# Routing products as units of the shared bank, and another order of stages in a one-core attention and mixture-of-experts layer

**Profile.** The page is one execution under the profiler, slowest core; times in us unless marked ns, Lnnn a source line. Parts: engine busy times, 40 slices in busy tenths (PEclk is TensorE's granted clock), DMA queues, the critical chain, the costliest instruction groups (busy, mean ns, idle before and its releaser), DMA issues.

```text
span 1182.4 us, 19689 instructions
## 1 busy us (share of the span) xinstructions
PE 1043.6 (88%) x6424; PEld 826.8 (70%) x6424; DVE 732.6 (62%) x2231; ACT 778.1 (66%) x1984; POOL 447.2 (38%) x732
## 2 busy tenths in 40 slices
PE   4999999999999999999999999999997967666865
PEld 3777787777677767686778677767785747666754
DVE  4765656665666566756675666476657684444464
ACT  4887877767776777767776777587766753344321
POOL 3433323235323532344224332442243133443673
PEclk9999999999999999999999999999998978999986
DMA  5511112112111211112111111111111712444344
GB/s 196 161 36 37 37 37 55 36 37 67 42 36 37 62 47 36 36 46 60 40 30 52 45 39 34 54 54 36 37 55 53 215 63 73 143 142 134 117 138 129
DMA packets 41924, 82.35 MB, mean 70 GB/s; under 512 B 5664, under 2 KB 21856, under 8 KB 41824
## 3 DMA queue, kind: packets, MB, share of 16 engines
q1 hardware_dynamic: 37216, 68.51, 20.5%
q0 software_dynamic: 4608, 12.59, 3.4%
HBM read 24.95 MB, written 22.54 MB: 40 GB/s over the span
## 4 chain that ended last, share of the span: by engine, by line
PE 53%; DVE 15%; POOL 10%; ACT 8%; issue 6%; DMA 6%; SPq 1%; POOLq 0%; DVEq 0%
PE aux_bank L1160 13%; PE kq_bank L1160 12%; PE z_bank L1246 9%; PE sc_bank L1214 7%; PE pt_bank L1228 7%; DVE s_sb L812 5%; POOL v_sb L516 4%; DMA xnT<-grouped_x 3%; POOL grouped_x L453 3%; POOL s_sb L438 3%; ACT pt_sb L586 2%; ACT s_sb L574 2%; DMA grouped_x<-xn,index 2%; DVE q_stk L801 2%; PE z_bank L1160 1%
## 5 line engine op out<-in xcount | busy, mean ns | idle before, releaser
L438 POOL TENSOR_SCALAR s_sb<-s_sb,row_inv 128x512 f32<-128x512 f32 x488 | 255.9, 542 | 548.8 <-DVE row_inv L821 546.0
L574 ACT ACTIVATE s_sb<-s_sb,neg_max 128x512 f32<-128x512 f32 (+3 forms) x512 | 282.5, 556 | 29.4 <-DVE neg_max L812 27.7
L812 DVE CUSTOM_DVE_ANT_0 s_sb<-sc_bank,mask 128x512 f32<-128x512 f32 (+3 forms) x512 | 220.5, 487 | 96.7 <-PE sc_bank L1214 96.2
L1160 PE MATMUL kq_bank<-xnT,w_split 128*128 128x512 f32 x816 | 227.6, 415 | 9.4 <-DVE w_split L734 3.7
L586 ACT ACTIVATE pt_sb<-pt_bank 128x512 f32<-128x512 f32 (+1 forms) x384 | 198.9, 518 | 39.9 <-PE pt_bank L1228 39.1
L1228 PE MATMUL pt_bank<-ident,s_sb 128*128 128x128 f32 x1280 | 190.1, 280 | 37.7 <-ACT pt_sb L586 30.1
L1160 PEld LDWEIGHTS kq_bank<-xnT,w_split 128*128 128x128 f32 x816 | 147.8, 194 | 67.1 <-issue 32.1
L1214 PEld LDWEIGHTS sc_bank<-k_dup,q_stk 128*128 128x128 f32 x1024 | 172.8, 190 | 23.0 <-issue 1.4
L1228 PEld LDWEIGHTS pt_bank<-ident,s_sb 128*128 128x128 f32 x1280 | 140.5, 141 | 58.5 <-issue 41.9
L1214 PE MATMUL sc_bank<-k_dup,q_stk 128*128 128x512 f32 (+3 forms) x1024 | 178.0, 316 | 0.0
L1246 PE MATMUL z_bank<-pt_sb,v_sb 128*64 128x512 f32 (+3 forms) x1024 | 170.7, 455 | 0.0
(11 more groups left out here) (180 smaller groups left out, 1109.8 us busy)
## 6 DMA issues: line engine op xcount, KB each, us to landing
k_dup<-k_dup SPq DMA_DIRECT2D x128, 256.0 KB
xnT<-grouped_x SPq DMA_DIRECT2D x31, 256.0 KB, 2.7
grouped_y<-pt_sb SPq DMA_DIRECT2D x31, 256.0 KB, 2.0
x_sb<-x SPq DMA_DIRECT2D x8, 512.0 KB, 7.5
y<-x_sb SPq DMA_DIRECT2D x8, 512.0 KB, 3.4
v_sb<-w SPq DMA_DIRECT2D x8, 256.0 KB, 3.7
grouped_x<-mask SPq DMA_DIRECT2D x8, 256.0 KB, 2.7
grouped_x<-mask SPq DMA_DIRECT2D x1, 1792.0 KB, 8.7
```

Source lines behind the costliest of these rows:

```text
L438: last = pool.tensor_scalar(s, s, row_inv[:, head % 2, t:t + 1], 1.0, ALU.mult, ALU.mult)
L574: act.activation(s, s, ACT.Exp, bias=neg_max[:, head % 2, t:t + 1], scale=-1.0, accum_out=row_sum[:, head % 2, t:t + 1]).then_inc(exp_done, 1)
L812: dve.tensor_tensor_reduce(out=s_sb[:, head % 2, S_AT[t]:S_AT[t] + n], in0=sc_bank[unit][:, at:at + n], in1=mask[:, SEQ - n:SEQ], scale=-S ...
L1160: last = pe.matmul(out_ap, s, v, start=(n == 0), stop=(n == len(terms) - 1))
```

**Starting point.**

| what | value |
|---|---|
| time, median of 3 | 1188.65 us (1188.53 to 1189.07) |
| the profiled execution | 1184.49 us |
| its span in the trace | 1182.4 us |
| PE busy | 1043.6 us (88%) |
| ACT busy | 778.1 us (66%) |
| DVE busy | 732.6 us (62%) |
| POOL busy | 447.2 us (38%) |
| mean granted clock of TensorE | 0.964 of full speed |

**Reference program.**

```python
x = x + attention(layernorm(x))          # 16 heads of 64, causal, softmax
xt = layernorm(x).reshape(-1, 256)
gates = softmax(xt @ gate_w)              # 8 experts
topk_g, topk_i = top_k(gates, 2)
tok_w = topk_g.sum(-1)
sel = (topk_i[:, :, None] == arange(8)).any(1)
h = gelu(einsum('nd,edh->enh', xt, w1) + b1)     # 256 -> 128
y = einsum('enh,ehd->end', h, w2) + b2           # 128 -> 256
x = x + einsum('end,ne,n->nd', y, sel, tok_w)
```

**Modification.**

- The places of batches 0 to 5 and all logits become units of `aux_bank`, at head 1 and head 14; `scores` no longer waits for them. `select` stays in head 1 but runs ahead of the reciprocals.
- The 8 scatters of a batch are issued at `h` 2, 3 and 4 (three, three and two), where they were four each at `h` 4 and 5; statistics of the next batch move from `h` 0 to 3.
- In the SP queue, the load of block j + 4 stands ahead of the store of block j.
- The split of w2 and b2 into parts goes from behind the last head to its last two heads (ACT) and ahead of the blocks (POOL); both first blocks are transposed, and the first is sent up, before the last head's transposes.
- The gate of batch 6, and the statistics, the norm, the transposes and the logits of batch 7, go among the blocks; of these, the parts of batch 7's transposed norm now lie in `zT`. The combines of batches 3 to 5 come later in the dense stage.

The diff, cut to its core (other places only rename buffers and semaphores, or drop calls of what moved):

```diff
@@ -57,6 +57,7 @@
     V1_AT, V0_AT = (1, 4, 5, 6), (9, 14, 15, NH)
     O1_AT, O0_AT = (2, 3), (10, 11)
     XNT_AT, MXT_AT = (7, 8), (12, 13)
+    PLACES_AT, LOGITS_IN = 1, 14
     def units_of(b, h):
@@ -64,6 +65,8 @@
         if b > 0 and h == V0_AT[3] - NH:
             units.append(("v0", b, 3))
         units += [("v1", b, t) for t in range(NT) if h == V1_AT[t]]
+        if 0 <= b - 2 < NS and h == PLACES_AT:
+            units.append(("places", b - 2, 0))
         if b > 0:
             units += [("o1", b - 1, u) for u in range(2) if h == O1_AT[u]]
             units += [("mxt", b - 1, u) for u in range(NC) if h == MXT_AT[u]]
@@ -71,6 +74,8 @@
             units += [("xnt", b + 1, u) for u in range(NC) if h == XNT_AT[u]]
             units += [("v0", b + 1, t) for t in range(NT - 1) if h == V0_AT[t]]
         units += [("o0", b, u) for u in range(2) if h == O0_AT[u]]
+        if b > 0 and h == LOGITS_IN:
+            units.append(("logits", b - 1, 0))
         return units
     def units_before(b, h):
@@ -84,6 +89,7 @@
         for h in range(NH):
             aux_order += units_of(b, h)
     aux_order += [("o1", NB - 1, u) for u in range(2)] + [("mxt", NB - 1, u) for u in range(NC)]
+    aux_order.append(("logits", NB - 1, 0))
     aux_at = {unit: n for n, unit in enumerate(aux_order)}
     split_at = {unit: n for n, unit in enumerate(u for u in aux_order if u[0] in ("xnt", "mxt"))}
...
@@ -221,13 +228,12 @@
         up_bank = [kq_bank, pt_bank[0]]
         mask_bank = [pt_bank[1], z_bank]
         y_bank = sc_bank[0:2]
-        route_bank = sc_bank[2]
+        selT_bank = aux_bank
         xgT_bank = sc_bank[0:2]
-        hg_bank = [kq_bank[:, 0:GB], z_bank[:, 0:GB]]
+        hg_bank = [kq_bank[:, 0:GB], sc_bank[2][:, 0:GB]]
         yg_bank = pt_bank
-
-        logit_part = sc_bank[1][:, 384:448]
-        place_part = sc_bank[2][:, 384:424].rearrange("p (t e) -> p t e", e=NE)
+        logit_part = aux_bank[:, 0:2 * NE * NT]
+        place_part = aux_bank[:, 0:NE * (NT + 1)].rearrange("p (t e) -> p t e", e=NE)
         d_x0, d_x1, d_x = sem("d_x0"), sem("d_x1"), sem("d_x")
         d_w = [sem(f"d_attn_w{i}") for i in range(4)]
...
@@ -272,14 +276,23 @@
         selT_made, selT_ready = sem("selT_made"), sem("selT_ready")
-        XNT_EXPERTS = [1, 2]
-        LOGITS_AT, GATES_AT, SELECT_AT, SELT_AT = 3, 5, 6, 7
-
-        COMBINE_AT = {(0, 3): 0, (0, 6): 1, (1, 0): 2, (1, 2): 3, (1, 4): 4, (1, 6): 5}
+        SELT_IN, STATS_IN, RSQRT_IN, NORM_IN, MXT_IN, LOGITS_BESIDE = 5, 2, 4, (7, 8, 9, 10), (13, 15), 18
+        GATES_AT, SELECT_AT, SELT_AT = 0, 1, 3
+
+        COMBINE_AT = {(0, 3): 0, (0, 6): 1, (1, 0): 2, (1, 3): 3, (1, 6): 4, (1, 7): 5}
+
+        SENT = list(itertools.product(range(NT), range(2)))
+        SENT_IN = {2: SENT[0:3], 3: SENT[3:6], 4: SENT[6:8]}
         def divides_on_pool(b, h):
             return not (b == 0 and h < 2) and not (b == NB - 1 and h >= 12)
+
+        def unit_parts(unit):
+
+            if unit[0:2] == ("mxt", NB - 1):
+                return xmT
+            return xnT[:, parts_buffer(unit)]
         def z_used(p, b):
@@ -360,21 +373,21 @@
             sp.wait_ge(kq_ready, 2 * NPAIR * NB)
             for j in range(NXG):
                 load_block(j)
-            sp.wait_ge(zero_set, 1)
-            for t in range(NT):
-                sp.dma_start(b2_raw[32 * t:32 * t + NE, :], b2).then_inc(d_b2, 16)
             sp.wait_ge(moe_w_lo, 1)
             for a in range(NT):
                 sp.dma_start(w1_raw[:, a, :].rearrange("p (e d) -> p e d", e=2),
                              w2[2 * a:2 * a + 2].rearrange("e p d -> p e d")).then_inc(d_w2, 16)
-            sp.wait_ge(moe_w_lo, 3)
+            sp.wait_ge(zero_set, 1)
+            for t in range(NT):
+                sp.dma_start(b2_raw[32 * t:32 * t + NE, :], b2).then_inc(d_b2, 16)
+            sp.wait_ge(moe_w_lo, 2)
             for t in range(NT):
                 sp.dma_start(b2s[0][32 * t + NE:32 * t + 2 * NE, :].bitcast(F32),
                              b2s[1][32 * t:32 * t + NE, :].bitcast(F32)).then_inc(d_b2lo, 16)
             for j in range(NBLK):
-                store_block(j)
                 if j + NXG < NBLK:
                     load_block(j + NXG)
+                store_block(j)
             def store_result(b):
                 sp.dma_start(out[b].rearrange("(t p) d -> p t d", p=P),
@@ -444,14 +457,13 @@
                                    w_part(i, 0).rearrange("p (c f) -> p c f", c=2).bitcast(F32), ALU.subtract)\
                     .then_inc(vo_lo, 1)
-            def scatter(r, tiles):
-
-                if tiles[0] == 0:
+            def scatter(r, sent):
+
+                if sent[0] == SENT[0]:
                     pool.wait_ge(route_step, routed(r, SLOTS))
-                for t in tiles:
-                    for k in range(2):
-                        pool.indirect_dma_start(xs, bass.IndirectOffsetOnAxis(ap=index[:, r, t, k:k + 1], axis=0),
-                                                xn[:, t, :], None).then_inc(d_scatter, 16)
+                for t, k in sent:
+                    pool.indirect_dma_start(xs, bass.IndirectOffsetOnAxis(ap=index[:, r, t, k:k + 1], axis=0),
+                                            xn[:, t, :], None).then_inc(d_scatter, 16)
             rsqrt(0)
             weight_lo(2)
@@ -460,52 +472,59 @@
                 for h in range(NH):
                     if divides_on_pool(b, h):
                         divide(b * NH + h)
-                    if h == 0 and b < NB - 1:
+                    if h == 5 and b < NB - 1:
                         rsqrt(b + 1)
                     if h == 6 and b == 0:
                         pool.iota(counts[:, 0:32].bitcast(I32), [[1, 32]], base=0, channel_multiplier=0)\
                             .then_inc(const_set, 1)
                         pool.iota(counts[:, 32:33].bitcast(I32), [[0, 1]], base=0, channel_multiplier=1)\
                             .then_inc(const_set, 1)
-                    if h in (4, 5) and 0 <= b - 2 < NS:
-                        scatter(b - 2, (0, 1) if h == 4 else (2, 3))
+                    if h in SENT_IN and 0 <= b - 2 < NS:
+                        scatter(b - 2, SENT_IN[h])
                     if h == 9 and b > 0:
                         rsqrt_moe(b - 1)
-            pool.wait_ge(aux_ready, aux_at["mxt", NB - 2, 1] + 1)
-            pool.memset(b2_raw, 0.0).then_inc(zero_set, 1)
             def expert_weight_lo(count, src, hi, lo):
                 pool.wait_ge(moe_w_hi, count)
                 pool.tensor_tensor(lo, src, hi.bitcast(F32), ALU.subtract).then_inc(moe_w_lo, 1)
-            expert_weight_lo(1, w1_raw, *(w_part(0, r).rearrange("p (a n) -> p a n", a=NT) for r in range(2)))
-            expert_weight_lo(2, w1_raw, *(w_part(1, r).rearrange("p (a n) -> p a n", a=NT) for r in range(2)))
-            expert_weight_lo(3, b2_raw, b2s[0], b2s[1])
-
-            def block_weights(j):
+            def block_up_weights(j):
                 e = pool.value_load(tab_exp[0:1, j:j + 1], min_val=0, max_val=NE - 1)
                 if j == 0:
-                    pool.wait_ge(sc_ready, 3 * NH * NB)
+                    pool.wait_ge(sc_ready, 3 * (NH * NB - 2))
                     pool.wait_ge(moe_w_lo, 1)
                 need(pool, hg_up, j - 1)
                 need(pool, hg_ready, j - 1)
                 pool.tensor_copy(b1_now[:, j % 2:j % 2 + 1], b1_sb[:, bass.ds(e, 1)])
                 pool.tensor_copy(w1_now[j % 2].rearrange("p (r n) -> p r n", r=2),
                                  w1_both[:, :, bass.ds(e * (NC * CAP), NC * CAP)]).then_inc(w1_copied, 1)
+                return e
+
+            def block_down_weights(j, e):
+
+                need(pool, yg_down, j - 1)
                 if j == 0:
-                    pool.wait_ge(moe_w_lo, 2)
-                need(pool, yg_down, j - 1)
+                    pool.wait_ge(moe_w_lo, 3)
                 pool.tensor_copy(w2_now[j % 2].rearrange("p (r n) -> p r n", r=2),
                                  w2_both[:, :, bass.ds(e * D, D)]).then_inc(w2_copied, 1)
+            expert_weight_lo(1, w1_raw, *(w_part(0, r).rearrange("p (a n) -> p a n", a=NT) for r in range(2)))
+            pool.wait_ge(aux_ready, aux_at["mxt", NB - 2, 1] + 1)
+            pool.memset(b2_raw, 0.0).then_inc(zero_set, 1)
             pool.wait_ge(tab_step, TAB)
+            first_experts = [block_up_weights(j) for j in range(2)]
+            expert_weight_lo(2, b2_raw, b2s[0], b2s[1])
+            expert_weight_lo(3, w1_raw, *(w_part(1, r).rearrange("p (a n) -> p a n", a=NT) for r in range(2)))
             for j in range(NBLK):
-                block_weights(j)
-                if j == 5:
+                block_down_weights(j, first_experts[j] if j < 2 else block_up_weights(j))
+                if j == RSQRT_IN:
                     rsqrt_moe(NB - 1)
                     shift(NB - 1)
+            pool.wait_ge(route_step, routed(NS + 1, HEAD))
```

(226 more changed lines are left out.)

17 lines of the change are left out of this document (6 added, 11 removed).

**Estimate beforehand.** The prediction took PE's wait for block loads to bound the block stage. Its terms, 30 (loads) + 5 (batch 7) + 4 (last head) - 1 (attention) = 38 us less, gave about 1150 us, between 1137 and 1167.

**Effect.** The kernel now needs 6.7% less time.

| what | before | changed |
|---|---|---|
| time, median | 1188.86 us (1188.53 to 1191.60, 4 runs) | 1110.24 us (1109.91 to 1110.64, 4 runs) |
| span of the profiled execution | 1182.4 us | 1108.1 us |
| PE busy | 1043.6 us (88%) | 1023.0 us (92%) |
| mean granted clock of TensorE | 0.964 | 0.984 |

The ratio is 0.9334 (95% interval 0.9318 to 0.935): 78.6 us less, where 38 us were forecast and the lower end of the range was 1137 us.

A forecast was written before the change was run, and what follows sets the result against it.

The forecast's parts named there:

- The block stage: Block stage: PE waits for loads queued behind stores; load first gains 30 us of the 36.7 us of waits.
- the step that failed: Attention: scores' waits for the places go, but shared-bank waits and delayed reciprocals cost more; 1 us lost.
- the 9.7 us of waits at the places: Attention: PE's waits of scores for the places, 9.7 us, were to go.
- the new units of the shared bank and the select chain: Attention: units in heads 1 and 14 wait for ACT to empty the bank, select delays reciprocals; net 1 us lost.
- The way to end slower: Attention: 6 places and 7 logits each hold PE about 4 us, 52 us in all, making 1193 us; slower 0.04.
- The last head and the dense stage: Behind the last head about 4 us gained; batch 7's work leaving the dense stage for the blocks, net 5 us.
- the weights' split and batch 6's gate: Behind the last head: moving both from there gains about 4 us, an estimate.
- batch 7's work: Dense stage: norm, transposes and logits join the blocks, costing PE and DVE a few microseconds there; net gain 5 us.

**Why the prediction was too small.**

**The main cause.** The kernel became 78.6 us faster mainly by three separate waits that the change took away, and the three edits that remove them give 66.6 us when only they are made: the block load ahead of the store (33.6 us alone), the scatters earlier in the batch (14.5 us alone) and the places' products at a point where their masks are done (18.9 us alone). The forecast of 38 us had the first of these and missed the other two.

**The block stage: right.** The forecast said that PE waits for block loads because each stands in SyncE's queue behind the store of a block whose result isn't ready, and that 30 us come back. With the order alone changed the kernel took 1152.44 us against 1186.04 us, and PE's wait for loads fell from 36.7 to 7.3 us; in the changed kernel the stage from the first to the last store is 28.9 us shorter. The chain of waits of the kernel before shows the loop that was cut:

```profile
1004.18 0.70 DVE pt_sb L1077
1004.88 0.02 issue
1004.90 0.33 SPq L355
1005.23 0.04 issue
1005.27 0.28 SPq L347
...
1006.37 2.58 DMA xnT<-grouped_x
1008.95 0.04 issue
1008.99 0.66 PE sc_bank L1343 x4
```

The result's copy on DVE (L1077), its store's issue (L355), the read of the row at which the load starts (L347), the load, and PE's transposes follow each other, though the load needs nothing of the store. The Trainium skill says in "DMA: Bandwidth & Descriptors", in the section "Anatomy of one DMA — SWDGE (gpsimd) path", that "DMA engines do not wait on semaphores": a wait is served by the sequencer that issues, ahead of dispatch. The trace agrees: SyncE issues the store 0.02 us behind the end of the copy that it waits for, and reads the row of the load only behind that (1005.27 us, 0.37 us after 1004.90 us).

**Attention: the step that failed.** The forecast counted 1 us lost there: the 9.7 us of waits at the places would go, and the new units of the shared bank and the select chain would cost 1 us more than that. The last mask came 30.4 us earlier. Three things were wrong in that term:

1. The forecast did not count the scatters. In the kernel before, DVE's norm of the next batch waits for scatters that still read its buffer, 15.9 us in 5 waits, on DVE and so in no row of PE's waits. With only the scatters earlier the kernel was 14.5 us faster; with only them put back, the changed kernel took 1125.59 us, 15.4 us more.
2. The stall of the places was read the wrong way round and priced by its own length. The forecast took the 9.7 us for scores that wait for the places; in the row the places' products wait for the masks of their own head. In the kernel before, such a wait of 1.75 us is followed by 3.4 us at a granted clock of 0.50, the 1.2 GHz level. With the products moved behind other work of the same head, still in the score bank, the clock from 300 to 840 us went from 0.98 to 1.00 and the time fell by 18.9 us, about twice the waits.
3. The price of the new units and the select chain, 10.7 us by that sum, was a guess that no row bore out. In the changed kernel PE waits 2.8 us in all for the shared bank before the places and has no wait for it before the logits; heads 0 and 1 of batch 4 together take 14.8 us, where they took 15.1 us. But the bank gives nothing either: with the scatters and the places' products merely moved, attention ended at 927.8 us, against 928.6 us in the changed kernel.

**The way to end slower: ruled out.** It took 4 us for each of 13 new units, 52 us in all; the 2.8 us in 6 waits say that they cost almost nothing. Its 1193 us doesn't follow from the forecast's terms either: 52 us on top of 1150 us are 1202 us.

**The last head and the dense stage: right in kind.** 4 us were forecast for the weights' split and batch 6's gate moved out of the stretch behind the last head; from the last mask to the first store it is 22.6 us in place of 29.2 us, 6.6 us less. 5 us were forecast net for batch 7's work moved among the blocks; from the last store to the end it is 77.9 us in place of 86.3 us, 8.4 us less. What that work costs among the blocks is not shown: the stores take 79.0 us with it, and without it 74.1 us where only the load order was changed (at a clock of 1.00) and 81.6 us with all three edits (at 0.94). So the net gain of this part, 5 us in the forecast, is some 3.5 us by the first comparison and all of the 8.4 us by the second. The three edits leave 11 to 12 us of the whole gain to these two parts; no run tried either alone, and which of the moved pieces brings what stays open.

**What to carry to other kernels.**

A wait is worth looking for on every engine that the bottleneck follows: with PE busy for 93% of attention (890.64 of the first 960 us), DVE's 15.9 us of waits for a DMA became 14.5 us of time. In an in-order queue, put what waits for nothing ahead of what waits: the load ahead of the store, and a small product where its inputs are already done. A PSUM region of its own isn't needed for that; the place in the order was enough.

**What the runs showed of the hardware.**

- A stall of TensorE under 2 us, in a stretch that is otherwise full, can be followed by a halved clock: 1.75 us of wait, then 3.4 us at 0.50 in batch 4 of the kernel before. In batch 2 the clock stayed at 1.00 behind a wait of 1.8 us. The head with the wait took 10.7 us in batch 4 and 9.2 us in batch 2, and 7.8 us in both with the products moved: by these rows the wait cost 1.4 us and the halved clock 1.5 us more. The Trainium skill gives two levels of this clock, 1.2 and 2.4 GHz, in "TensorE: Matmul & The Clock Gate", section "What's actually happening"; the traces agree, as that stretch is at 0.50 and the one in batch 2 at 1.00.
- An indirect scatter of 128 rows of 1 KB holds GpSimd for about 1.0 us, and the next starts 1.3 us after the start of the one before. POOL at its step for head 5 of batch 4 of the kernel before, as a timeline:

```profile
525.92 2.07 POOL L438 TENSOR_SCALAR s_sb<-s_sb,row_inv 128x512 f32<-128x512 f32 x4
528.16 1.03 POOL L453 DMA_INDIRECT grouped_x<-xn,index  x1 [0.17 <-issue]
529.49 0.99 POOL L453 DMA_INDIRECT grouped_x<-xn,index  x1 [0.30 <-issue]
530.78 0.97 POOL L453 DMA_INDIRECT grouped_x<-xn,index  x1 [0.30 <-issue]
532.06 0.96 POOL L453 DMA_INDIRECT grouped_x<-xn,index  x1 [0.30 <-issue]
533.05 2.07 POOL L438 TENSOR_SCALAR s_sb<-s_sb,row_inv 128x512 f32<-128x512 f32 x4
```

Four of them between two divisions of 2.07 us take 5.1 us (527.99 to 533.05), so where they stand matters to all that follows on that engine, and to whoever writes the buffer that they read.
